# Tile order where GpSimd normalises, and the order of the first maxima and adapters, in a transformer block on one core

**Profiler page.** The page is one execution under the profiler, slowest core; times in us unless marked ns, Lnnn a source line. Parts: engine busy times, 40 slices in busy tenths (PEclk is TensorE's granted clock), DMA queues, the critical chain, the costliest instruction groups (busy, mean ns, idle before and its releaser), DMA issues.

```text
span 942.4 us, 12001 instructions
## 1 busy us (share of the span) xinstructions
PE 925.9 (98%) x4448; PEld 680.2 (72%) x4448; DVE 606.2 (64%) x745; ACT 355.8 (38%) x577; POOL 337.9 (36%) x253
## 2 busy tenths in 40 slices
PE   8989999999999999999999999999999999999998
PEld 6655566666565556567888888888888888888886
DVE  6767876677667767867856655644665366556437
ACT  3345565555555555663232313123212213122120
POOL 4446789887988798881100000000000000000000
PEclk7989999999999999999999999999999999999999
DMA  6513323442353338510202101002010011010012
GB/s 256 125 56 74 107 69 90 135 113 68 97 141 104 78 89 245 147 46 16 96 1 90 45 1 45 1 0 90 1 45 1 1 31 60 1 45 29 18 45 90
DMA packets 27305, 65.67 MB, mean 70 GB/s; under 512 B 4720, under 2 KB 4976, under 8 KB 25456
## 3 DMA queue, kind: packets, MB, share of 16 engines
q1 hardware_dynamic: 26592, 64.25, 23.5%
q10 hardware_dynamic: 656, 0.66, 0.2%
HBM read 32.25 MB, written 7.34 MB: 42 GB/s over the span
## 4 chain that ended last, share of the span: by engine, by line
PE 81%; POOL 8%; issue 5%; DVE 4%; ACT 1%; DMA 1%; POOLq 0%; ACTq 0%; DVEq 0%
PE bank L390 14%; PE bank L391 13%; PE bank L392 13%; PE max_banks L390 9%; PE max_banks L391 9%; PE max_banks L392 9%; POOL p_sum L813 6%; PE bank L513 4%; PE bank L546 4%; PE max_banks L527 2%; POOL x_in L799 2%; DVE neg_max L1082 1%; PE bank L560 1%; ACT probs L955 1%; PE bank L493 1%
## 5 line engine op out<-in xcount | busy, mean ns | idle before, releaser
L955 ACT ACTIVATE probs<-bank 128x512 f32<-128x512 f32 x256 | 151.0, 598 | 114.1 <-PE bank L513 80.5
L1082 DVE TENSOR_REDUCE neg_max<-max_banks 128x4 f32<-128x2048 f32 x64 | 146.1, 2283 | 51.3 <-PE max_banks L527 51.2
L813 POOL TENSOR_TENSOR p_sum<-p_sum,probs 128x512 f32<-128x512 f32 x128 | 171.3, 1370 | 13.8 <-ACT probs L955 13.6
L513 PE MATMUL bank<-stack 97*128 97x512 f32 x256 | 109.0, 433 | 5.5 <-ACT probs L955 5.2
L813 POOL TENSOR_TENSOR p_sum<-probs 128x512 f32<-128x512 f32 x64 | 88.6, 1412 | 53.3 <-PE bank L560 36.9
L1252 DVE TENSOR_TENSOR h<-max_banks,silu 128x512 f32<-128x512 f32 x30 | 20.7, 691 | 92.0 <-PE max_banks L392 92.0
L830 ACT ACTIVATE hT_hi<-h 128x2048 fp32r<-128x2048 f32 x15 | 28.8, 1917 | 134.0 <-PE bank L392 85.1
L513 PEld LDWEIGHTS bank<-stack 97*128 97x128 f32 x256 | 48.1, 189 | 37.6 <-issue 14.6
L390 PE MATMUL bank<-xn2T_hi,gu_hi 128*128 128x512 f32 x192 | 74.8, 390 | 0.0
L390 PE MATMUL max_banks<-xn2T_hi,gu_hi 128*128 128x512 f32 x192 | 74.8, 390 | 0.0
L391 PE MATMUL bank<-xn2T_lo,gu_hi 128*128 128x512 f32 x192 | 74.7, 389 | 0.0
(11 more groups left out here) (173 smaller groups left out, 1985.0 us busy)
## 6 DMA issues: line engine op xcount, KB each, us to landing
stack<-qk_parts SPq DMA_DIRECT2D x192, 128.0 KB, 2.3
gu_raw<-w_gu_in SPq DMA_DIRECT2D x16, 512.0 KB, 3.3
x_in<-x_in SPq DMA_DIRECT2D x8, 512.0 KB, 4.9
x_res<-x_in SPq DMA_DIRECT2D x16, 256.0 KB, 3.0
dn_raw<-w_down_in SPq DMA_DIRECT2D x4, 1024.0 KB, 4.9
x_dram<-x_res SPq DMA_DIRECT2D x12, 256.0 KB, 2.2
x_in<-x_dram SPq DMA_DIRECT2D x6, 512.0 KB, 6.6
y<-x_dram SPq DMA_DIRECT2D x3, 1024.0 KB, 7.2
```

The source lines that it names most:

```text
L513: nc.tensor.matmul(ps_s[u % 2][:], held[0:STACK + 1, 1, j, kt * P:(kt + 1) * P], held[0:STACK + 1, 0, j, :], start=True, stop=True).then_i ...
L813: nc.gpsimd.tensor_tensor(p_sum[:, j, :], a, probs[:, kt % 2, j, :], ALU.add)\
L955: nc.scalar.activation(probs[:, kt % 2, j, :], ps_s[u % 2][:], ACT.Exp, scale=SCALE)\
L1082: nc.vector.tensor_reduce(neg_max[:, n % 2, t:UNITS:TT], max_banks[:], AX.X, ALU.max, negate=True)\
```

**Old kernel.**

| what | value |
|---|---|
| median of three runs | 944.45 us |
| the profiled execution's own time | 944.28 us |
| its span | 942.4 us |
| PE busy | 925.9 us (98%) |
| VectorE, ScalarE, GpSimd busy | 606.2, 355.8, 337.9 us |
| chain that ended last, by engine | PE 81%, POOL 8%, issue 5%, DVE 4% |
| granted tensor clock, mean | 0.989 |

**Computes.**

```python
def lora_linear(x, W, b, Bm, Am):
    return x @ W.T + b + 0.5 * ((x @ Bm.T) @ Am.T)

xn = layernorm(x)
q, k, v = (split_heads(lora_linear(xn, *of)) for of in (Q, K, V))
attn = softmax(q @ k.T * 32 ** -0.5)
x = x + lora_linear(merge_heads(attn @ v), *O)
xn = layernorm(x)
h = silu(xn @ w_gate) * (xn @ w_up)
x = x + keep_2_largest_of_4(h) @ w_down
```

**Patch.** In slots 0 and 2 of batches 1 and 2 a tile of q or k stands between the two tiles of v or of the output projection; chunks in the last window start a unit earlier where no q or k tile has just left (group 3 onwards). In slot 2 the high and low parts of two outputs are split off later. In the start, the low part of the adapters is taken on VectorE instead of GpSimd, and the first two row tiles are normalised before the next two are measured; the output projection's last two adapter quarters and the transpose of group 0's maxima stand inside v's second tile; ScalarE stores the maxima's row before it copies that tile; and the load of batch 1's rows waits for that row. In group 0 every maxima step stands one unit later.

```diff
--- before.py
+++ after.py
@@ -41,12 +41,12 @@
 
 
 
-PROJECT_AT = {w * GH + u: chunks for w in range(KK - 1) for u, chunks in {1: (0,), 2: (1,), 3: (2, 3)}.items()}
-PROJECT_AT.update({UNITS - 2: (0, 1), UNITS - 1: (2, 3)})
+PROJECT_AT = {1: (0,), 2: (1,), 3: (2, 3)}
+PROJECT_LATE = {2: (0, 1), 3: (2, 3)}
 SUM_UNIT = 4
 RECIP_UNIT, NORM_UNIT = (6, 12, 6, 6), (7, 14, 7, 7)
-O_HI_AT = ({13: (1,)}, {}, {9: (2,), 13: (1,)}, {9: (1,)})
-O_LO_AT = ({14: (1,)}, {}, {10: (2,), 14: (1,)}, {10: (1,)})
+O_HI_AT = ({13: (1,)}, {}, {12: (2,), 14: (1,)}, {9: (1,)})
+O_LO_AT = ({14: (1,)}, {}, {13: (2,), 15: (1,)}, {10: (1,)})
 BN_AT, AGGR_AT = {2: (0,), 3: (1,), 14: (2, 3)}, 15
 BN0_AT, AGGR0_AT, NORMALISE0_AT = {9: (0, 1), 10: (2, 3)}, 12, {1: 0, 3: 1, 5: 2, 7: 3}
 LN_UNIT, LN_FIRST_UNIT = 3, 9
@@ -74,7 +74,14 @@
     else:
         own = (first, (first[0], first[1] + 1))
     qk = (("q", n + 3), ("k", n + 3)) if n + 3 < NG else (None, None)
-    return tuple(a or t for a, t in zip(qk + own if slot == GROUPS - 1 else own + qk, tail))
+    if slot == GROUPS - 1:
+        tiles = qk + own
+    elif slot == 1 or b == LAST:
+
+        tiles = own + qk
+    else:
+        tiles = (own[0], qk[0], own[1], qk[1])
+    return tuple(a or t for a, t in zip(tiles, tail))
 
 
 def leaving(n, u):
@@ -82,6 +89,14 @@
     if u % GH:
         return None
     return windows(n)[u // GH - 1] if u else windows(n - 1)[KK - 1] if n else None
+
+
+def chunks_at(n, u):
+
+    out = leaving(n, UNITS - GH)
+
+    late = u >= UNITS - GH and (n < GROUPS - 1 or out and out[0] in ("q", "k"))
+    return (PROJECT_LATE if late else PROJECT_AT).get(u % GH, ())
 
 
 def bank_uses():
@@ -108,7 +123,7 @@
 
     of = ((n + 1, 2), (n + 1, 3), (n + 2, 0), (n + 2, 1))
     if n == 0:
-        return {1: (1, 1), 4: (1, 2), 7: (1, 3), 11: (2, 0), 14: (2, 1)}
+        return {2: (1, 1), 5: (1, 2), 8: (1, 3), 12: (2, 0), 15: (2, 1)}
     if n == 1:
         return dict(zip((0, 4, 12, 15), of))
     return dict(zip((0, 6, 10, 13) if n % GROUPS == 1 else (0, 4, 8, 12), of))
@@ -116,7 +131,7 @@
 
 def max_t_unit(n):
 
-    return 10 if n == 0 else 8 if n > 1 and n % GROUPS == 1 else 7
+    return 11 if n == 0 else 8 if n > 1 and n % GROUPS == 1 else 7
 
 
 def block_kernel(nc, x, wqkvo, lora, bias_cols, bo_rows, w_gu, w_down, out):
@@ -321,6 +336,8 @@
 
             stack(0)
             stack(1)
+
+            sp.wait_ge(row_loaded, 16)
             load_x_in(1)
             for n in range(NG):
                 b, slot = divmod(n, GROUPS)
@@ -616,12 +633,13 @@
             maxima(0, 3)
             for c in range(KT):
                 project_v(("v", 1), c)
-            transpose_max(0)
-            for c in range(2, KT):
-                lora_vo(3, c)
+                if c == 1:
+                    for quarter in range(2, KT):
+                        lora_vo(3, quarter)
+                    transpose_max(0)
+            maxima(1, 0)
 
             pe.wait_ge(lora_done[3], KT)
-            maxima(1, 0)
             pe.wait_ge(consts_ready, 3 + RING)
 
             for n in range(NG):
@@ -644,8 +662,8 @@
                     if slot == 1 and b and u == 2 * GH + 1:
                         pe.wait_ge(ln_done, TT * (b + 2))
                     key = windows(n)[u // GH]
-                    if key and u in PROJECT_AT:
-                        for c in PROJECT_AT[u]:
+                    if key:
+                        for c in chunks_at(n, u):
                             project(key, c)
                     if n == 1 and u == LN_FIRST_UNIT or slot == 1 and b and u == LN_UNIT:
 
@@ -770,9 +788,6 @@
                     .then_inc(x_res_ready, 1)
 
             pool.wait_ge(consts_ready, 3)
-            pool.wait_ge(lora_hi_done, 1)
-            nc.gpsimd.tensor_tensor(lora_lo[:], lora_raw[:], lora_hi[:].bitcast(F32), ALU.subtract)\
-                .then_inc(lora_lo_done, 1)
             for i in range(2):
                 inverse_deviation(0, slice(2 * i, 2 * i + 2))
             weight_lo(0, range(2))
@@ -922,9 +937,9 @@
             keep_v(0)
             weight_hi(3, 0)
             weight_hi(3, 1)
-            keep_v(1)
             max_row(0)
             store_row(0)
+            keep_v(1)
             weight_hi(3, 2)
             weight_hi(3, 3)
 
@@ -1151,8 +1166,13 @@
                     x_loaded(0, t)
                     x_stats(0, t, x_in[:, t, :])
                 aggregate(0, tiles)
-            for t in range(TT):
-                normalise(0, t)
+                if i == 0:
+
+                    dve.wait_ge(lora_hi_done, 1)
+                    nc.vector.tensor_tensor(lora_lo[:], lora_raw[:], lora_hi[:].bitcast(F32), ALU.subtract)\
+                        .then_inc(lora_lo_done, 1)
+                for t in tiles:
+                    normalise(0, t)
             for c in range(2):
                 add_lora(0, c)
             for t in range(2):
```

**Estimate beforehand.** The prediction took the tensor engine as full from about 120 us, so only the first 60 us could move the end. It summed 944.45 - 1.2 (start) - 1.6 (clock) = 941.7 us, range 938.6 to 944.4.

**After the run.** Faster: a run takes 0.77% less time than it did.

| what | before | after |
|---|---|---|
| median | 944.1 us (4 runs) | 936.96 us (4 runs, 935.23 to 937.65) |
| ratio to before | 1 | 0.9923 (0.9906 to 0.9940) |
| profiled execution's own time | 944.28 us | 937.0 us |
| its span | 942.4 us | 935.2 us |
| PE busy | 925.9 us | 920.5 us |

The account below looks back on a forecast made before the run.

Parts of the forecast that it names:

- the new order of tiles and chunks: From about 120 us, tensor engine full: q and v order, later output halves, chunks' new units give nothing either way.
- The start: First 60 us: the only stretch that can move the end, every microsecond saved there reaching the full tensor engine; 2.75 us.
- The wait for the first reduction: Group 1's first maxima: reduction some 1.1 us earlier, a projection chunk of about 0.7 us filling the wait; 1.8 us.
- VectorE's start: Start: VectorE takes on some 1.2 us of work and comes to the weights 0.6 us later, leaving 1.2 us gain.
- The clock: 30 to 60 us: clock of 0.89 loses some 3.3 us; shorter gaps may prevent the fall, half counted, 1.6 us.
- The strongest way to the other side: Four exchanged groups: tensor engine waits 0.9 us each for q's bank, clock falls as before; 946.8 us; slower given 0.06.

Follow-up runs that it names:

- the steady part alone: Kernel before with only the tile order of slots 0 and 2, the chunks' units and the later output halves changed: 939.48 us, ratio 0.9958.

**Why the prediction was right or wrong.**

The direction was right and the size was not: 2.75 us were forecast and 7.1 came, 1.6 us beyond the range.

**The main cause, and the step that failed.** The prediction gave the new order of tiles and chunks from 120 us on "nothing either way", because the tensor engine was busy for 29.82 of 30 us there. With that part alone (tile order, later output halves, earlier chunks) the kernel took 939.48 us, 4.0 us less by its ratio of 0.9958. This is the larger half of the 7.1 us. The busy time was misread. Matmul records of 0.39 us start 0.23 us apart, so a wait of some tenths disappears under their ends. In the last window of a group two scores stood back to back, with no chunk between, and the tensor engine waited for an exponential: 0.92 us from the first score to the next chunk, against 0.33 us with the chunk a unit earlier. The time from the sums of group 2 to those of group 3 shows it at once: 22.51 us before, 22.18 after. The Trainium skill warns of this measure, in "Perfetto Trace Analysis", section "Identifying the Most-Contended Engine": matmul busy share doesn't tell how near the engine is to its limit, since matmuls are pipelined. The trace agrees, by this 0.33 us in a stretch that reads over 99% busy.

**How this part divides.** The steps from one group's sums to the next add up to 3.7 us from group 3 to group 14. With the tiles exchanged and the output halves later, but the chunks left late, two groups of slot 0 won 0.2 us each and two of slot 2 won 0.4 us each, 1.2 us in all. The other 2.5 us came with the chunk a unit earlier. With the chunks early and the tiles in their old order the kernel took 947.02 us (943.37 to 957.02), slower than before. There k's first chunk stands a unit after q's departure; it waited 0.47 us until VectorE had taken q's low part out of the bank, and groups 4, 5 and 6 took 0.25 to 0.28 us longer each. So the exchange puts a tile of v or of the output, which only one engine copies, ahead of the early chunk.

**The start: a sum that came out, with terms that did not.** All of the 2.75 us forecast lay in the start. With the start alone changed the median was 941.34 us, 2.8 us less by its ratio of 0.9970 (0.8 to 4.7 us by its interval). That agreement is luck in part, as the next three terms show.

**The wait for the first reduction.** Forecast were a reduction 1.1 us earlier and 0.7 us of chunk in the wait. It came 0.59 us earlier (48.51 against 49.10): the wait of 0.78 us ahead of the first maxima went, and 0.15 us of it were used up by a later start. The 1.1 us was mis-sized, since only that wait could go and the adapters' matmuls still had to be done. The wait of 1.80 us was filled by scores and a chunk, down to 0.13 us.

**VectorE's start.** A delay of 0.6 us was forecast. The last low part of q's weights came 0.52 us later (21.30 against 20.78), and the first adapter matmul of v 0.15 us later (27.60 against 27.45). But the start varies between executions: a profiled kernel with the old start and the same granted clock over the first 30 us as the changed one (0.83, where the kernel before had 0.77) has that matmul at 27.02 us. Held against that, the delay is 0.58 us, and the term was about right.

**The clock.** Half of 3.3 us was counted. In the profiled execution the clock held at 1.00 from 30 to 60 us, where it was 0.89 before, so the whole 3.3 us of that stretch came back there. In profiles with only one of two parts of the change put back the clock was 0.89 again. With group 0's maxima at their old units it was at half from a wait of 1.08 us on, and the sums of group 0 came 4.2 us later; with the adapter quarters back behind v's tile it was at half from 49.9 us, and the sums came 2.9 us later. These are single profiles of slower executions. The quickest executions of the two took 936.91 and 936.23 us, at mean clocks of 0.994 and 0.995, and the full change took 935.23 to 937.65. So the clock can fall without either part; it doesn't each time, and how often is not shown. By the sums of group 0 the whole new start had won 5.0 us in the profiled executions, and 3.5 us held against a kernel with the old start whose first 30 us had the same clock.

**The strongest way to the other side.** The prediction feared that the tensor engine waits for q's bank between v's tiles while GpSimd adds. That did not happen in the full change: groups 4 and 8 took 0.5 us less from sums to sums. A stall of a like kind is shown by the run with old order and early chunks, but on k's bank: VectorE's oT_lo (the low part of an attention output) took 8.36 us beside GpSimd's additions, k's low part stood behind it, and the tensor engine idled 4.67 us. The Trainium skill has a rule that bears on it, in "SBUF — State Buffer", section "SBUF: two separate sides": a VectorE operation with two inputs in SBUF and a GpSimd operation that reads SBUF lock each other out. oT_lo has two such inputs; the copy of q's low part, which reads one of its inputs from PSUM, took its usual 0.75 us during the same additions (at 253.00 us). The trace agrees in kind, but VectorE stood through several GpSimd instructions and not one.

**What was given back.** From the sums of group 1 to those of group 2 the kernel took 22.39 us instead of 21.06. Windows view of the kernel after:

```profile
106.00:111.00 5.00, 4.53 (x28) 1.47 (x25) 3.64 (x4) 3.00 (x6) 4.27 (x4) 1.00 0.01 2
111.00:116.00 5.00, 4.63 (x15) 3.56 (x16) 4.30 (x4) 3.32 (x7) 5.00 (x5) 0.66 0.00 0
```

The third window of group 2 has no tile, the tensor engine waits 0.45 and 0.39 us there, and then the clock is 0.66 over 5 us. The kernel before has such waits too (0.45 and 0.60 us) and kept its clock, and so did the kernel with the steady part alone, whose waits there are the same 0.45 and 0.39 us. What decides whether the clock falls in group 2 is open: of the seven profiles of changed kernels, only that of the full change and the one with the quarters put back show it (22.39 and 22.37 us), and no run isolates it.

**What to carry to other kernels.**

A tensor engine that reads 99% busy can still wait: measure from one mark of a stage to the next, and look at the starts of the matmuls, not at their busy sum. Where two short dependent matmuls stand back to back, put a piece of independent work between them, and let that piece use a bank that only one engine has to clear. Short waits early in a kernel can cost far more than themselves when the clock falls with them (3.3 us here), so look for all the waits of such a stretch and not for one. And where a start varies between executions (1.5 us here with the same program), hold a mark of one profile against several.

**What the runs showed of the hardware.**

The clock fell to half within the second of two waits of 0.71 and 1.08 us (group 0's units put back), and at 49.9 us, behind one of 0.78 us (adapter quarters put back); it held through one of 0.70 us in the full change. After the same two waits of 0.45 and 0.39 us in group 2 it fell in the full change and held in the kernel with the steady part alone. Up to the sums of group 0 the kernel before and the one with the early chunks in the old order are the same program, yet the granted clock of the first 30 us was 0.77 in one and 0.89 in the other, and those sums started at 82.83 and 81.36 us. VectorE can be held up for over 8 us beside a GpSimd that never pauses: oT_lo took 0.74 us at its least and 8.36 us at its most, and ended 0.55 us after GpSimd's last addition. The kernel in which that happened took 943.37 to 957.02 us in ten runs; the one profile, of the longest, has two such stalls, in batches 2 and 3.
